# Setup, folded weights and latents in one unrolled block; head keys from fp32r parts and head reciprocals by way of DRAM

### What is the reference?

```python
x = x + attn_a(layernorm(x), ...)
# attn_a, 8 heads of 128 + 32, latents of 32:
c_q = h_t @ W_DQ + b_DQ
c_kv = h_t @ W_DKV + b_DKV
q_c = c_q @ W_UQ + b_UQ        # per head 128
k_c = c_kv @ W_UK + b_UK
v_c = c_kv @ W_UV + b_UV
q_r = c_q @ W_QR + b_QR        # per head 32
k_r = h_t @ W_KR + b_KR        # one for all heads
scores = einsum('bhsd,bhtd->bhst', [q_c, q_r], [k_c, k_r]) * scale
attn = softmax(scores)
o = einsum('bhst,bhtd->bhsd', attn, v_c)
return o @ W_O + b_O
```

### What does the change do?

The three blocks ahead of the heads become one block, front, with one software pipeline over the 8 batches that is unrolled; loads are issued on two queues and waited for in parts, and the folding stands between the batches. C.bias_o is added in mix(a) by a product of the identity with it. The key latent becomes 128 rows of fp32r (high part in rows 0 to 63, low part in rows 64 to 127) and the folded matrix a high and a low fp32r part, so the keys are two fp32r products of 128 rows in place of one fp32 product of 65; their bias is added behind, per head. The sums are stored to DRAM as 4 x 512, fetched as 128 x 16, inverted, stored, and fetched again spread over 32 rows per head; SyncE issues all of it, and the blank rows too. The core of the diff:

```diff
+def front(nc, C, T, L):
...
+        def unrolled(slot):
+            for u in range(B + 2):
+                slot(u, lambda d: Item(u - d, (u - d) % 2, 0) if 0 <= u - d < B else None)
...
         @block.sync
         def _(eng):
+            def rows(b):
+                eng.dma_start(C.x[:, b, :, :], T["x"].rearrange("b (t p) d -> b p t d", p=P)[b]).then_inc(x_loaded[b], 16)
+            rows(0)
             for dst, w, b in ((uq, "W_UQ", "b_UQ"), (uk, "W_UK", "b_UK"), (uv, "W_UV", "b_UV"), (qr, "W_QR", "b_QR")):
+                eng.dma_start(dst[0:DC, :], T[w]).then_inc(up_loaded, 16)
+                eng.dma_start(dst[DC:n1, :], row(b)).then_inc(up_loaded, 16)
+            eng.dma_start(wg[:], T["wg"]).then_inc(gate_loaded, 16)
+            rows(1)
+            eng.dma_start(wo[:], T["W_O"].rearrange("(h p) n -> p h n", p=P)).then_inc(out_loaded, 16)
+            eng.dma_start(bo[:], row("b_O").to_broadcast([P, D])).then_inc(out_loaded, 16)
+            for b in range(2, B):
+                rows(b)
+            for dst, name in ((C.sw1, "sw1"), (C.sw3, "sw3"), (C.sw2, "sw2")):
+                eng.dma_start(dst[:], T[name].rearrange("(k p) n -> p k n", p=P)).then_inc(shared_loaded, 16)
+            eng.wait_ge(shared_loaded, 48)
...
+        @block.vector
...
+            def weights_shaped():
+                eng.wait_ge(turned, 2)
...
+            def folded_weights():
+                eng.wait_ge(gt_psum, 1)
+                for i in range(2):
+                    eng.tensor_copy(gt[:, 4 * i:4 * i + 4, :], pgt[i]).then_inc(copied, 1)
+                eng.wait_ge(out_psum, 1)
+                eng.tensor_copy(C.wvo[:], pvo).then_inc(copied, 1)
+                eng.wait_ge(copied, 3)
+                eng.memset(gt[KD:KKW, :, ROW_M:ROW_M + 2], 1.0).then_inc(copied, 1)
+                eng.tensor_copy(C.gt_high[0:KD, :, :], gt[0:KD, :, :]).then_inc(copied, 1)
+            def folded_low():
+                eng.wait_ge(copied, 5)
+                eng.tensor_copy(C.gt_high[KD:P, :, :], C.gt_high[0:KD, :, :].bitcast(F32))
+                eng.tensor_tensor(C.gt_low[0:KD, :, :], gt[0:KD, :, :], C.gt_high[0:KD, :, :].bitcast(F32), ALU.subtract)
+                eng.wait_ge(out_psum, 2)
+                eng.tensor_tensor(C.bias_o[:], pbo, bo[:], ALU.add)
+                eng.wait_ge(bias_psum, 1)
+                eng.tensor_copy(C.bias_k[:], pbk).then_inc(copied, 1)
+                eng.wait_ge(copied, 6)
+                eng.tensor_scalar(C.bias_k_lo[:], C.bias_k[:], C.lo_k[:, 0:1], None, ALU.mult)
+            def slot(u, item):
+                if x := item(1):
+                    norm.applied(eng, C, lambda t: C.x[:, x.n, t, :], x.n, lambda t: hn[x.p][:, t, :],
+                                 lambda: wait(eng, ht_psum, x.n - 1), normed)
+                if y := item(0):
+                    moments(y)
+                if z := item(2):
+                    eng.wait_ge(chi_ready, z.n + 1)
+                    eng.scalar_tensor_tensor(L.cm[0:KS, z.n, :], chi[z.p][0:KS, :].bitcast(F32), lo_c[0:KS, 0:1], csum[z.p][0:KS, :],
+                                             ALU.mult, ALU.add).then_inc(c_stacked, 1)
+                    eng.wait_ge(kk_high, z.n + 1)
+                    eng.scalar_tensor_tensor(L.kk[:, z.n, :], khi[z.p][:].bitcast(F32), lo_kk[:, 0:1], kk[z.p][:],
+                                             ALU.mult, ALU.add).then_inc(kk_stacked, 1)
+                    eng.wait_ge(vt_psum, z.n + 1)
+                    eng.tensor_scalar(L.vt[:, z.n, :, :], p_vt[:, :, 0:DC], 1.0, None, ALU.mult).then_inc(kept, 1)
+                if u == 1:
+                    weights_shaped()
+                if u == 3:
+                    folded_weights()
+                if u == 5:
+                    folded_low()
+            unrolled(slot)
...
+        @block.scalar
+        def _(eng):
...
+                eng.dma_start(wc[:, :, a:z], T["W_DQ"].rearrange("(k p) n -> p k n", p=P)).then_inc(latent_loaded, 16)
+                eng.dma_start(bias_c[a:z, :], column("b_DQ")).then_inc(latent_loaded, 16)
+            for a in (0, KD):
+                eng.dma_start(wkk[:, :, a:a + DC], T["W_DKV"].rearrange("(k p) n -> p k n", p=P)).then_inc(latent_loaded, 16)
+                eng.dma_start(wkk[:, :, a + DC:a + KD], T["W_KR"].rearrange("(k p) n -> p k n", p=P)).then_inc(latent_loaded, 16)
+                eng.dma_start(bias_kk[a:a + DC, :], column("b_DKV")).then_inc(latent_loaded, 16)
+                eng.dma_start(bias_kk[a + DC:a + KD, :], column("b_KR")).then_inc(latent_loaded, 16)
+            eng.wait_ge(latent_loaded, LATENT_LOADS * 16)
...
+            def slot(u, item):
+                if x := item(1):
+                    eng.wait_ge(ht_psum, x.n + 1)
+                    wait(eng, kk_psum, x.n - 1)
+                    for k in range(DK):
+                        eng.activation(ht[x.p][:, k, :], p_ht[k][:], ACT.Copy).then_inc(ht_ready, 1)
+                    eng.wait_ge(c_psum, x.n + 1)
+                    wait(eng, c_stacked, x.n - 1)
+                    eng.activation(csum[x.p][:], p_c[:], ACT.Identity, bias=bias_c[:, 0:1]).then_inc(csum_ready, 1)
+                    eng.wait_ge(csum_ready, x.n + 1)
+                    eng.activation(chi[x.p][:], csum[x.p][:], ACT.Copy).then_inc(chi_ready, 1)
+                    eng.wait_ge(kk_psum, x.n + 1)
+                    wait(eng, kk_stacked, x.n - 1)
+                    wait(eng, vt_psum, x.n - 1)
+                    eng.activation(kk[x.p][:], p_kk[:], ACT.Identity, bias=bias_kk[:, 0:1]).then_inc(kk_ready, 1)
+                    eng.wait_ge(kk_ready, x.n + 1)
+                    eng.activation(khi[x.p][:], kk[x.p][:], ACT.Copy).then_inc(kk_high, 1)
+            unrolled(slot)
...
         @block.tensor
         def _(eng):
...
+            def weights_folded():
+                eng.wait_ge(shaped, 21)
...
+            def biases():
+                eng.wait_ge(copied, 4)
+                for h in range(HA):
+                    ins = eng.matmul(pbo, buv[:, h, :], wo[:, h, :], start=(h == 0), stop=(h == HA - 1))
+                ins.then_inc(out_psum, 1)
+                for h in range(HA):
+                    ins = eng.matmul(pbk[:, h:h + 1], gt[:, h, :], C.ident[0:KKW, KD:KKW], start=True, stop=True)
+                ins.then_inc(bias_psum, 1)
+            eng.wait_ge(ident_ready, 1)
+            weights_turned()
             def slot(u, item):
...
-    SHIFT, WEIGH, COPY, NORM = 5, 6, 6, 10
+    SHIFT, WEIGH = 5, 6
+    COPY, FETCH, INVERT, SPREAD, NORM = 9, 10, 11, 12, 14
...
-        @block.gpsimd
-        def _(eng):
-            blank_rows(eng, blank, blank_ready)
-            eng.dma_start(T["xs"][TOKENS:TOKENS + CAP, :].rearrange("(i p) d -> p i d", p=P), blank[:, :, 0:D]).then_inc(blank_stored, 16)
-            with eng.Fori(0, E) as e:
-                wait_apart(eng, C, exp_done, e * (NA // E) * QT)
-                eng.dma_start(T["xe"].rearrange("(e i p) d -> e p i d", i=CT, p=P)[e], blank[:]).then_inc(blank_stored, 16)
-            eng.wait_ge(blank_stored, 16 * (E + 1))
...
+            def loads(x):
...
+                    eng.dma_start(vt[c][:], L.vt[:, b, :, :]).then_inc(vt_loaded[c], 16)
+                wait_apart(eng, C, t_psum, four(x) * 16 - 19 + h % FOUR)
+                eng.dma_start(cm[x.p % RB][0:ROW_KB, :].bitcast(F32), L.cm[0:ROW_KB, b, :].bitcast(F32)).then_inc(cm_loaded[x.p % RB], 16)
+            def fetched(x):
+                wait_apart(eng, C, sums_ready, four(x) + 1)
+                eng.dma_start(T["sums"][four(x)], sums[0:P:DC, :]).then_inc(sums_stored, 16)
+                wait_apart(eng, C, sums_stored, four(x) * 16 + 16)
+                wait_apart(eng, C, rec_done, four(x))
+                wait_apart(eng, C, recs_stored, four(x) * 16)
+                eng.dma_start(rec[:], T["sums"].rearrange("f h (r c) -> f (h r) c", r=DC)[four(x)]).then_inc(sums_fetched, 16)
+            def spread_over(x):
+                wait_apart(eng, C, rec_done, four(x) + 1)
+                eng.dma_start(T["recs"].rearrange("f h (r c) -> f (h r) c", r=DC)[four(x)], rec[:]).then_inc(recs_stored, 16)
+                wait_apart(eng, C, recs_stored, four(x) * 16 + 16)
+                wait_apart(eng, C, u_done, four(x))
+                for h in range(FOUR):
+                    eng.dma_start(spread[h * DC:(h + 1) * DC, :], T["recs"][four(x), h:h + 1, :].to_broadcast([DC, S])).then_inc(recs_spread, 16)
+            def slot(u, item):
+                if x := item(0):
+                    loads(x)
+                    if x.p % 2 == 0:
+                        eng.dma_start(T["xe"].rearrange("(e i p) d -> e p i d", i=CT, p=P)[x.turn * (R // 2) + x.p // 2], blank[:]).then_inc(blank_stored, 16)
+                if (x := item(FETCH)) and u % FOUR == FETCH % FOUR:
+                    fetched(x)
+                if (x := item(SPREAD)) and u % FOUR == SPREAD % FOUR:
+                    spread_over(x)
+            pipeline(eng, NA, R, NORM, slot)
...
```

(104 more changed lines are left out.)

366 lines of the change are left out of this document (151 added, 215 removed).

### What does the profiler show before the change?

The page is one execution under the profiler, slowest core; times in us unless marked ns, Lnnn a source line. Parts: engine busy times, 40 slices in busy tenths (PEclk is TensorE's granted clock), DMA queues, the critical chain, the costliest instruction groups (busy, mean ns, idle before and its releaser), DMA issues. The chain is left out here.

```text
span 2749.2 us, 49153 instructions
## 1 busy us (share of the span) xinstructions
PE 2387.1 (87%) x15468; PEld 1773.6 (65%) x15468; DVE 1555.4 (57%) x3654; ACT 1339.7 (49%) x3213; POOL 1281.7 (47%) x1353
## 2 busy tenths in 40 slices
PE   4699999687599999579999999999979985999993
PEld 2343333454499999556666666666657755999993
DVE  3678888566355555356665665665525653555551
ACT  1367777122255555345655655656611213655551
POOL 0100000277377888723333333333304573778885
PEclk8789999888799999889999999999989987999997
DMA  3223332143578787621111111111134435787875
GB/s 92 63 84 114 119 120 91 73 148 129 161 158 176 164 181 165 124 87 53 46 53 54 46 53 54 46 53 56 53 134 158 159 128 146 180 171 167 178 163 103
DMA packets 214983, 309.34 MB, mean 113 GB/s; under 512 B 19646, under 2 KB 170130, under 8 KB 214680
## 3 DMA queue, kind: packets, MB, share of 16 engines
q1 hardware_dynamic: 144872, 177.44, 20.6%
q0 software_dynamic: 69808, 127.64, 20.5%
q10 hardware_dynamic: 128, 2.10, 0.2%
HBM read 133.84 MB, written 157.19 MB: 106 GB/s over the span
## 5 line engine op out<-in xcount | busy, mean ns | idle before, releaser
L1529 POOL TENSOR_SCALAR hb_pr<-hb_pr,hb_rec 128x128 f32<-128x128 f32 (+3 forms) x512 | 262.6, 529 | 426.3 <-DVE hb_rec L1721 426.3
L1672 ACT ACTIVATE hb_pr<-hb_p_s,hb_nmax 128x128 f32<-128x128 f32 (+3 forms) x512 | 265.5, 525 | 221.8 <-DVE hb_nmax L1717 221.8
L1377 POOL DMA_INDIRECT token_rows<-eb_y,eb_token x160 | 260.4, 1628 | 88.2 <-issue 47.7
L1377 POOL DMA_INDIRECT token_rows<-ea_y,ea_token x160 | 260.3, 1627 | 88.3 <-issue 48.6
L1717 DVE TENSOR_REDUCE hb_nmax<-hb_p_s 128x2 f32<-128x256 f32 (+3 forms) x256 | 204.4, 820 | 12.3 <-PE hb_p_s L1595 6.0
L1608 PE MATMUL hb_p_t<-k_ident,hb_pr 128*128 128x128 f32 x1280 | 178.8, 279 | 28.2 <-POOL hb_pr L1529 20.7
L751 DVE TENSOR_REDUCE ha_nmax<-ha_p_s 128x1 f32<-128x512 f32 x256 | 174.9, 690 | 46.6 <-PE ha_p_s L613 40.0
L689 ACT ACTIVATE ha_pt<-ha_p_t 128x512 f32<-128x512 f32 x256 | 146.5, 598 | 84.8 <-PE ha_p_t L629 82.8
L1608 PEld LDWEIGHTS hb_p_t<-k_ident,hb_pr 128*128 128x128 f32 x1280 | 141.1, 141 | 70.1 <-issue 30.8
L558 POOL DMA_DIRECT2D expert_in<-ha_blank x32 | 28.1, 877 | 332.1 <-ACT ha_pt L689 321.6
L1620 PE MATMUL hb_p_o<-hb_pt,hb_v 128*64 128x512 f32 (+3 forms) x1024 | 151.9, 439 | 0.8 <-ACT hb_pt L1690 0.8
(11 more groups left out here) (387 smaller groups left out, 6543.0 us busy)
## 6 DMA issues: line engine op xcount, KB each, us to landing
ea_w<-in_L_ffn_w SPq DMA_DIRECT2D x96, 256.0 KB
eb_w<-in_L_ffn_w SPq DMA_DIRECT2D x96, 256.0 KB
expert_in<-ha_blank POOLq DMA_DIRECT2D x32, 722.5 KB, 4.8
ea_xin<-expert_in SPq DMA_DIRECT2D x32, 722.5 KB
expert_in<-hb_blank POOLq DMA_DIRECT2D x32, 722.5 KB, 4.7
eb_xin<-expert_in SPq DMA_DIRECT2D x32, 722.5 KB
heads_b_out<-hb_o SPq DMA_DIRECT2D x64, 256.0 KB, 2.0
mb_oT<-heads_b_out SPq DMA_DIRECT2D x8, 2048.0 KB, 9.1
```

The source lines that it names most:

```text
L1377: eng.indirect_dma_start(T["xs"], bass.IndirectOffsetOnAxis(ap=token[x.p][:, i:i + 1], axis=0), y[x.p % 2][:, i, :], None, bounds_check=TO ...
L1529: ins = eng.tensor_scalar(pr[x.p % 2][:, h, part], pr[x.p % 2][:, h, part], rec[:, t, h:h + 1], 1.0, ALU.mult, ALU.mult)
L1672: ins = eng.activation(pr[x.p % 2][:, h, part], p_s[t % 2][:, h, 0:(t + 1) * P], ACT.Exp, bias=nmax[:, t, h:h + 1], accum_out=sums[:, t, h ...
```

### What were the times without the change?

| what | value |
|---|---|
| time, median of 3 runs | 2754.93 us (2754.7 to 2760.49) |
| the profiled execution, its time and its span | 2750.83 us, 2749.2 us |
| PE, DVE, ACT, POOL busy | 2387.1, 1555.4, 1339.7, 1281.7 us |
| setup_common, setup_a, prepare_a, heads_a (from, to) | 0 to 7, 7 to 38, 38 to 112, 112 to about 495 us |
| bias added to x in prepare_a (VectorE, 8 instructions) | 9.7 us busy |
| projection of one batch in mix(a), 8 fp32 products | 3.62 us |
| table loads of ScalarE in prepare_a (8) | 10.3 us busy |

### What happened to the run time?

Change in run time: -1.7%.

The changed kernel takes 2709.42 us (median; 2707.25 to 2712.9), the kernel before 2756.96 us on the same occasion: a ratio of 0.9833, 95% interval 0.982 to 0.9846, 47.5 us less. The profiled execution has a span of 2707.1 us against 2749.2 us, 42.1 us less.

A forecast was written before the change was run, and what follows sets the result against it. The prediction took TensorE to bound the heads, and hops and waiting blocks, with no engine full, to set the time ahead of them. Its terms, -33 -16 +6 +1 = -42 us, took 2755 to 2713 us, range 2696 to 2732.

The forecast's parts named there:

- front: Setup and latents ahead of the heads: joined in one unrolled block, they end near 79 us instead of 112, 33 us off.
- key products: In each of 64 heads: two fp32r products take 0.6 us against 0.85 for one fp32 product, 16 us off.
- end of the heads: Behind the last sums: four transfers in a row, about 9 us, replace 3.39 us of reciprocals, 6 us on.
- bias products: In mix(a): about 1.8 us a batch falls in a 3.91 us gap where TensorE waits: nothing, 1 us at most.
- a fuller TensorE would find a lower clock: Caveat to the sum: a busier TensorE may get a lower granted clock, already 0.82 in the latents; no size given.
- TensorE is the bound: In the heads: TensorE, busy 99.34 of 100 us, sets the time, so cheaper keys save about 0.25 us a head.
- VectorE's lighter load: In the heads: with VectorE at 87.53 of 100 us, fewer reciprocals on it bring next to nothing.
- In the loop they cost nothing: In the loop of the heads: the transfers of the sums have one to two slots of 5.3 us to hide in.

### Why was the prediction right in its sum and wrong in two terms?

The forecast was 2713 us, between 2696 and 2732 us; measured were 2709.42 us. The sum was -33 (front), -16 (key products), +6 (end of the heads), +1 (bias products). The front and the end of the heads came out near their size, the key products and the bias products did not. These two errors, about 12 us too much gain and 8 us too little, largely cancelled: that the total came out within 4 us is in good part luck.

**The main cause is the joined block ahead of the heads: 35.8 us of the 42.1 us between the profiled executions.** With this block (and the bias products) alone and the old heads behind it, the kernel took 2704.76 us, no more than the changed kernel. Before, constants, folding and latents were three blocks with a barrier behind each, and the first latents product started at 51.81 us; in one block, with the loads on two queues and x asked for first, it starts at 17.63 us.

The forecast for this part was an end near 79 us where 112 us stood: 59 us of TensorE's work, 8 us of first loads and 10 us of hops. The size held; the working held only roughly. These three parts add up to 77 us, not 79 us. The old latents did not end at 112 us: their last batch ran on to 118 us, and the heads' first load came at 118.87 us. The new one came at 83.10 us. Both ends are later than put, by 7 and 4 us. TensorE's busy time up to there is 58.1 us, near the 59 us put, so the time in which it does not work is 25 us, not 18 us. The fear that a fuller TensorE would find a lower clock did not come true: between 38 and 75 us the granted clock is 0.95, in the old latents it was 0.82.

The new form of the keys costs 8.6 us here: with the old heads behind it this part ended at 74.5 us, not 83.1 us. Of these, 6.6 us are the high and low parts of the latent and of the folded matrix, and 2.0 us are SyncE's first load for the heads, which now waits behind the blank rows. Most of the gain is the early loads and the layer norm beside them: with the folding put back ahead of the batches in the same block, the kernel was only 7.5 us slower. The folding, about 14 us of TensorE work, is then paid between the batches, and what pays for it is that a batch fell from 8.57 us to 6.11 us. VectorE set the batch before: it added the bias to x, waited for ScalarE's part and made both latents in one fixed order. Taking only the addition out of the kernel before brought its batch to 7.4 us. Where the remaining 1.3 us come from was not tested. The latents' bias is now added by ScalarE, the engines' orders are others, and ScalarE's table load of 1.28 us, which stood in each of the eight old batches beside VectorE's work, now comes once. In the new batch ScalarE passes without a pause from its last conversion to the copy that TensorE waits for, so one table load between them would make the batch about 7.4 us long, an estimate from 6.11 and 1.28 us.

**The key products: 16 us forecast, 3 to 4 us measured, and next to nothing at full clock. This step failed.** It read "TensorE is the bound, busy 99.34 of 100 us" and concluded that time saved on TensorE is time saved. The products did get cheaper, 0.85 us to 0.47 us. But the slot is set by a chain: last scores product, row maximum (0.69 us), two small instructions on VectorE, turning of the maxima, 1.59 us in all, and only behind that do TensorE's next products come. The key products stood beside this chain, in its shadow. In the kernel before, TensorE's work there took about as long as the chain, so its row was full, and yet what the key products save became a wait. Two runs show it: with one key product less again, the kernel took 2708.55 us, no less; with the turning of the maxima two products later in TensorE's order it took 2685.45 us, 24.0 us less, of which 19.6 us lie in the heads, with slots of 4.99 us for 5.36 us. The sign had stood in the profile: TensorE's row of busy time is made from modelled ends, and in the kernel before, the weight load of the turning already waited for VectorE 40 times between 200 and 430 us, 12.0 us in all:

```profile
PEld ha_p_m L620 <- DVE ha_mrow L757: 12.0, 40, 0.3
```

The Trainium skill, page "Perfetto Trace Analysis", section "Identifying the Most-Contended Engine", says that the busy share of the matmuls is not a good measure of how close TensorE is to its roofline. By that rule 99 of 100 us is no proof of a bound, and this trace agrees, since a product less in each slot (0.23 us) moved nothing. VectorE's lighter load, 72.03 us in 100 for 87.53 us, moved nothing either: what counts is how long the chain through it is, not how full it is, and the reciprocals did not stand in the chain.

**The end of the heads: 6 us forecast, about 6 us measured.** From the copy of the last sums to the last product it is 10.9 us for 4.8 us, with four transfers in a row. The first of them took 1.96 us from its issue to the issue of the next (447.73 to 449.69). In the loop they cost nothing, as forecast: VectorE waited for one only in the last two groups of heads, where nothing else was left to do.

Yet the heads as a stage are 1.9 us shorter, not longer: the loop itself (first to last copy of a key) fell from 337.9 us to 330.0 us. Its first eight slots took 35.0 us for 41.5 us, the 55 behind them only 1.3 us less. Around the start of the loop the granted clock was at half, for 27 us in the new kernel and 38 us in the old. The first five slots lie wholly at half clock in both, and they fell from 22.75 us to 19.64 us. This is where the cheaper keys did count:

```profile
124.08 0.60 ACT L676 ACTIVATE ha_khi<-ha_p_k 128x512 fp32r<-128x512 f32 x1 [6.84 <-PE ha_p_k L604]
127.63 0.60 ACT L676 ACTIVATE ha_khi<-ha_p_k 128x512 fp32r<-128x512 f32 x1 [2.95 <-PE ha_p_k L604]
```

```profile
88.17 0.78 ACT L723 ACTIVATE ha_klo<-ha_p_k,a_bias_k_lo,a_lo_k 128x512 fp32r<-128x512 f32 x1 [9.00 <-PE ha_p_k L652]
91.04 0.78 ACT L723 ACTIVATE ha_klo<-ha_p_k,a_bias_k_lo,a_lo_k 128x512 fp32r<-128x512 f32 x1 [2.10 <-PE ha_p_k L652]
```

The first slot is 3.55 us in the kernel before, 2.87 us in the changed one, and 2.45 us in the changed one with a key product less. The second slot, too, is 0.43 us shorter with a key product less; the third to fifth are as long, so there the rest of the heads' changes may have its part. With the old heads behind the new front the first slot is 3.54 us again, the first five slots are 22.74 us, the loop 336.7 us and the stage, without the round trips, the same 375.8 us. The three slots behind the first five are 3.4 us shorter than before. Most of that is when the clock rose, and that varies with the same code: with only the bias products left out of the changed kernel, the clock stayed at half for 34 us, and the loop took 332.7 us.

**The bias products: +1 us forecast, -6.8 us measured. The gap was read rightly, and its effect on the clock was missed.** The forecast let them fall in a gap of 3.91 us in which TensorE waits, and called them free. They are more than free. Behind the gap of 3.91 us TensorE's clock was at half, and eight turnings took 1.97 us; behind the gap filled to 2.27 us it was at full, and they took 1.09 us. Of the eight batches, the turnings took 1.97 us in five before and in one now. Over mix(a) the granted clock is 0.88 for 0.83. With the bias products alone added to the kernel before, mix(a) took 218.73 us for 225.25 us; with them alone taken from the changed kernel, 224.86 us for 218.43 us. The six profiled kernels with the products lie between 217.5 and 219.6 us, the two without at 224.9 and 225.3 us. The Trainium skill, page "TensorE: Matmul & The Clock Gate", section "Part 1: The HAM clock gate (the "warmup" mystery)", says that TensorE runs at 1.2 GHz after idling and at 2.4 GHz once it is busy. By that rule a filled gap can be worth more than it costs, and these traces agree, with a stage 6.4 to 6.5 us shorter for 20.4 us of added work.

The 2.4 us behind mix(a) are of the size by which that part differs between these kernels, which are alike there: 2027.4 to 2029.8 us in seven of the eight profiled executions (2038.9 us in the one with the new block and the old heads). The executions of the kernel before spread by 5 to 15 us, so the 5 us between the 47.5 us of the medians and the 42.1 us of the profiles are not explained further.

### What carries over to other kernels?

Before a product on a "full" TensorE is made cheaper, follow one slot from start to start and ask which instruction it would let start earlier. If the next wait is for a result of another engine, the saving turns into that wait. Here one instruction moved in the order was worth 19.6 us in the heads, and the cheaper key products 3 to 4 us. Blocks with barriers ahead of the main loop are cheap to find and cost what their loads and hops cost; join them and ask for the loop's own data first. Look also at what stands first on a queue behind them: blank rows ahead of the heads' first load cost 2.0 us here. A gap in which TensorE idles may also cost what follows it at half clock, so work moved into such a gap can pay twice.

### What did the runs show of the hardware that was not expected?

- Added TensorE work made a stage shorter: 64 records, 20.4 us busy, and mix(a) 6.5 us shorter in one pair of kernels and 6.4 us in the other. A turning had a median of 421 ns in the two kernels without the work and of 273 ns with it.
- The heads begin at half clock in every profile, 27 to 38 us of it, and the same heads with the same slots at full clock spent 27 us in one kernel and 34 us in another. In the changed kernel TensorE had idled 7.89 us ahead of them, waiting for the load of the keys' latent, and between 87 and 110 us it was busy 19.77 of 23 us at a granted clock of 0.53 before the clock rose.
- Round trips of 8 KB by way of DRAM cost the loop nothing beside stores of 722.5 KB every two heads on the same queue; only the last one shows.
